# Four-layer transformer on eight cores: a third buffer for bias rows, and another order of two transfers on SyncE's queue

**Profiler page.** One profiled execution on the slowest core, in us unless ns is written; L12 is line 12 of the kernel. 1 busy time (PEld: TensorE's weight loads), 2 busy tenths in 40 slices (PEclk: granted clock), 3 DMA queues, 4 the chain that ended last, 5 costly groups with the idle time before them and its releaser, 6 DMA issues. The chain is left out here.

```text
span 879.4 us, 18197 instructions; the slowest of 8 cores (872.3 to 879.4 us)
## 1 busy us (share of the span) xinstructions
PE 755.2 (86%) x6665; PEld 436.8 (50%) x6665; DVE 612.5 (70%) x1064; ACT 567.0 (64%) x1129; POOL 288.6 (33%) x467
## 2 busy tenths in 40 slices
PE   4699999999995368989999999999739969999857
PEld 2363333333334125555555555555427747777645
DVE  3577888888715738877888888886146748888834
ACT  4648877877783353777888888888615645555412
POOL 1550000000000163344544554452101148777400
PEclk9899999999997676989999999999959979999959
DMA  2211454454100354775668766753000132221100
GB/s 62 94 52 46 131 125 135 140 168 126 57 15 0 122 177 116 225 199 173 190 199 229 208 190 193 237 167 111 12 13 21 27 96 69 58 60 53 30 1 6
DMA packets 117362, 95.24 MB, mean 108 GB/s; under 512 B 20945, under 2 KB 104889, under 8 KB 117273
## 3 DMA queue, kind: packets, MB, share of 16 engines
q1 hardware_dynamic: 113129, 92.79, 36.4%
q10 hardware_dynamic: 4144, 1.30, 0.7%
HBM read 56.18 MB, written 37.52 MB: 107 GB/s over the span
## 5 line engine op out<-in xcount | busy, mean ns | idle before, releaser
L1310 DVE TENSOR_REDUCE l_att_negmax<-psum 128x1 f32<-128x1024 f32 x128 | 156.7, 1225 | 46.3 <-PE psum L1218 46.0
L1366 ACT ACTIVATE l_att_probsT<-psum 128x512 f32<-128x512 f32 x256 | 148.7, 597 | 39.7 <-PE psum L1240 38.0
L757 DVE TENSOR_REDUCE l_att_negmax<-psum 128x1 f32<-128x1024 f32 x128 | 156.8, 1225 | 4.4
L820 ACT ACTIVATE l_att_probsT<-psum 128x512 f32<-128x512 f32 x156 | 94.1, 606 | 19.4 <-PE psum L617 19.0
L1240 PE MATMUL psum<-l_att_qb,l_att_kb 75*128 75x512 bf16 x256 | 97.5, 384 | 0.5 <-ACT l_att_probsT L1366 0.3
L755 DVE TENSOR_TENSOR psum<-psum,l_att_bias 128x256 f32<-128x256 f32 (+1 forms) x128 | 52.7, 412 | 58.0 <-PE psum L593 37.4
L1256 PE MATMUL psum<-l_att_probsT,l_att_v 128*32 128x256 f32 x1024 | 81.6, 391 | 0.3 <-issue 0.2
L1218 PE MATMUL psum<-l_att_ka,l_att_qa 72*128 72x512 bf16 x256 | 76.5, 380 | 0.6 <-ACT l_h L1043 0.6
L2564 ACT ACTIVATE l_probs<-psum,l_negmax 128x1024 f32<-128x1024 f32 x32 | 35.7, 1115 | 56.5 <-DVE l_negmax L2443 56.5
L832 ACT ACTIVATE l_att_windows<-psum,l_att_negmax 128x256 f32<-128x256 f32 (+1 forms) x128 | 60.0, 469 | 12.6 <-DVE l_att_negmax L757 12.5
L608 PE MATMUL psum<-ident,l_att_windows 128*128 128x128 f32 x256 | 58.6, 290 | 8.8 <-DMA l_att_q<-l_att_max_rows 4.5
(11 more groups left out here) (406 smaller groups left out, 1624.3 us busy)
## 6 DMA issues: line engine op xcount, KB each, us to landing
l_att_bias<-l_bias_scratch SPq DMA_DIRECT2D x32, 512.0 KB, 7.1
l_band_scratch<-l_att_windows SPq DMA_DIRECT2D x32, 512.0 KB, 5.0
l_bias_scratch<-l_att_bias_rows SPq DMA_DIRECT2D x16, 512.0 KB, 7.2
l_att_band<-l_band_scratch SPq DMA_DIRECT2D x16, 512.0 KB, 5.7
l_bias_scratch<-l_fill SPq DMA_DIRECT2D x8, 384.0 KB
l_band_scratch<-l_fill SPq DMA_DIRECT2D x8, 384.0 KB
l_att_qa<-l_q_dram SPq DMA_DIRECT2D x16, 144.0 KB
l_att_ka<-l_k_dram SPq DMA_DIRECT2D x16, 144.0 KB
```

Of the source, the lines that this page charges most:

```text
L757: nc.vector.tensor_reduce(negmax[head % 2][:, u:u + 1], flat, AX.X, ALU.max, negate=True).then_inc(maxed, 1)
L820: nc.scalar.activation(probsT[n % NP][:, half * CH:(half + 1) * CH], turned_bank[half], ACT.Exp).then_inc(probs_ready[half], 1)
L1310: nc.vector.tensor_reduce(negmax[j][:, u:u + 1], score_bank[s % 2].rearrange("p a n -> p (a n)"), AX.X, ALU.max, negate=True).then_inc(max ...
L1366: nc.scalar.activation(probsT[s % NP][:, h * CH:(h + 1) * CH], turned_bank[h], ACT.Exp).then_inc(probs_ready[h], 1)
```

**Timings so far.**

- time, median of 3 runs: 889.59 us (889.21 to 891.77)
- the profiled execution's own time: 881.18 us
- its span (slowest of 8 cores): 879.4 us (872.3 to 879.4)
- busy over the span: PE 86%, DVE 70%, ACT 64%, POOL 33%
- granted clock of TensorE, mean of core 0: 0.932
- copies into the rows of maxima, first and last of 16: start at 346.1 and 611.6 us
- issues of the next head's keys in one head: 523.65 and 524.42 us
- store of bias rows, issue to landing: 7.2 us median, 512 KB
- gather of the band from 515 to 541 us: 6.1 us to landing, 512 KB

**Reference program.**

```python
dist = r[None, :] - r[:, None]
idx = jnp.clip(dist, -MRP, MRP) + MRP        # MRP = 64
rk, rv = embK[idx], embV[idx]
logits = jnp.einsum('bhqd,bhkd->bhqk', q, k) + jnp.einsum('bhqd,qkd->bhqk', q, rk)
w = jax.nn.softmax(logits, axis=-1)
out = jnp.einsum('bhqk,bhkd->bhqd', w, v) + jnp.einsum('bhqk,qkd->bhqd', w, rv)
```

**Patch.**

`bias_rows` gets a third buffer (NR = 3), and every user of it takes the buffer of `head % NR`. ScalarE's copy of the first half of a head now waits for the adds of three heads earlier, in place of two; its wait on the store of two heads earlier goes, as those adds come after that head's spread, which itself waits for its store. On SyncE's queue the issue of the rows of maxima moves ahead of the two issues of the next head's keys, with its wait.

```diff
-    NQS, NKS, NB, NW, NP = 5, 4, 3, 3, 5
+    NQS, NKS, NB, NW, NP, NR = 5, 4, 3, 3, 5, 3
...
-        bias_rows = [c.sb(ctx, f"{tag}_bias_rows{j}", [P, UT, P], F32) for j in range(2)]
+        bias_rows = [c.sb(ctx, f"{tag}_bias_rows{j}", [P, UT, P], F32) for j in range(NR)]
...
             for head in range(HB + 1):
+                if head > 0:
+                    place_max(head - 1)
                 if 0 < head < HB - 1:
                     keys(head + 1)
                 if head > 0:
-                    place_max(head - 1)
                     gather_band(head - 1)
...
-                rows = bias_rows[head % 2]
+                rows = bias_rows[head % NR]
...
                     if x == 0:
-                        after(act, bias_stored, 16 * (head - 1))
-                        after(act, bias_filled, 2 * (head - 1))
-                    nc.scalar.activation(bias_rows[head % 2][:, 4 * x:4 * x + 4, :], ...
+                        after(act, bias_filled, 2 * (head - NR + 1))
+                    nc.scalar.activation(bias_rows[head % NR][:, 4 * x:4 * x + 4, :], ...
```

More of the change, by code:

```diff
@@ L423, in store_bias @@
                         sp.wait_ge(bias_loaded[(head - 2) % NB][half], 16 * ((head - 2) // NB + 1))
-                sp.dma_start(rel["bias_rows"][head % 2], bias_rows[head % 2][:, :, :]).then_inc(bias_stored, 16)
+                sp.dma_start(rel["bias_rows"][head % 2], bias_rows[head % NR][:, :, :]).then_inc(bias_stored, 16)
             def skew_bias(head):
@@ L513, in fill_bias @@
                 pool.wait_ge(bias_loaded[j][half], 16 * (head // NB + 1))
-                nc.gpsimd.tensor_tensor(bias[j][:, us, 0:P], bias[j][:, us, 0:P], bias_rows[head % 2][:, us, :], ALU.add)                    .then_inc(bias_filled, 1)
+                nc.gpsimd.tensor_tensor(bias[j][:, us, 0:P], bias[j][:, us, 0:P], bias_rows[head % NR][:, us, :], ALU.add)                    .then_inc(bias_filled, 1)
             def mask_left(head, half):
@@ L852, in keep_chore @@
                     if x == 0:
-                        after(act, bias_stored, 16 * (head - 1))
-                        after(act, bias_filled, 2 * (head - 1))
-                    nc.scalar.activation(bias_rows[head % 2][:, 4 * x:4 * x + 4, :], side_bank.rearrange("p (u x) -> p u x", u=4), ACT.Copy)\
+                        after(act, bias_filled, 2 * (head - NR + 1))
+                    nc.scalar.activation(bias_rows[head % NR][:, 4 * x:4 * x + 4, :], side_bank.rearrange("p (u x) -> p u x", u=4), ACT.Copy)\
                         .then_inc(side_freed, 1)
```

**Effect.** The edit cost 1.1% of the run time.

The changed kernel takes 899.86 us, the median of 5 runs (899.31 to 901.24); the kernel before, run beside it, 889.21 us. The ratio is 1.0114 with a 95% interval of 1.0069 to 1.0158, so the change costs about 10 us. The forecast was 876.6 us and a range of 867 to 885 us. Medians here are of all executions of a kernel, ratios only of those in which neither die ran slow, so the two need not agree exactly.

A forecast was written before the change was run, and what follows sets the result against it. TensorE was taken to set the pace in the second layer's attention; of two waits worth 18.6 + 11.2 = 29.8 us, 13 us were to pass: 889.6 - 13 = 876.6 us, range 867 to 885 us.

The forecast's parts named there:

- a landing of 6.1 us leaves over 2 us for the band: Second layer's attention: the band's gather, issued at 528.38 and read by TensorE at 537.08, keeps over 2 us behind the keys.
- The other way out that it named: Band and skewed bias land behind the keys, TensorE or GpSimd waits about 1 us more per head: 893 us; slower 0.06.
- the keys themselves are needed only three steps after the maxima: On SyncE's queue, the next head's keys may go behind the maxima, being needed only three steps later; about 1.4 us issue.
- both waits vanish: ScalarE's wait for GpSimd's add, 18.6 us in 14 times, and TensorE's for the rows of maxima, 11.2 in 13, go.
- 13 us of them pass: Of the two waits' 29.8 us in the second layer's attention, 13 us shorten the kernel; the rest partly becomes other waits.
- The wait for the maxima: TensorE waits for the 6 KB rows of maxima, issued behind two transfers of keys: 11.2 us in 13 times.
- The ceiling: Most the change could save in the second layer's attention, both waits added: 18.6 + 11.2 = 29.8 us.

**Why the prediction was wrong.**

**What cost the time.** The new order on SyncE's queue makes the kernel slower: TensorE now waits for transfers that stand behind the keys' bytes. With the order changed alone, and two buffers as before, the ratio to the kernel before was 1.0104 (1.0071 to 1.0136), that of the whole change 1.0114 (1.0069 to 1.0158). The keys of the next head, 288 KB, had been moving while the queue waited for the maxima. Put behind that wait, they stand ahead of the gather of the band, the skewed bias and the query. With the whole change kept but the keys' transfers cut to an eighth of their bytes from the fifth head on, in as many issues, the ratio was 0.9836 (0.9802 to 0.9870); the later heads then work with stale keys, so this prices the bytes and is no kernel to use. The same cut in the kernel before gave 0.9896 (0.9792 to 1.0000). With the whole change, all bytes, and the keys issued earlier, behind the store of bias rows of the head before, it was 0.9840 (0.9799 to 0.9881).

The Trainium skill, in "DMA: Bandwidth & Descriptors", section "Queues, rings and completion order", says that on each DMA engine the descriptors of a ring are consumed in ring order. The landings here agree: on core 0 the band's gather took 8.1 us with the keys ahead of it in full, 5.7 us in the old order, and 4.6 us in the new order with the keys cut (medians of 16).

**That a landing of 6.1 us leaves over 2 us for the band: the step that failed.** The slack was computed rightly: the gather was issued at 528.38 us and its data first used at 537.08 us, and 537.08 - 528.38 - 6.1 = 2.6 us. But the issue and the landing both move with the change. On core 0 the gather is issued 2.39 us after the maxima in place of 0.84 (one head of each kernel), which is 1.55 us, and lands 8.1 - 5.7 = 2.4 us later after its issue, since it finds 288 KB ahead of it. Together 3.95 us, 1.35 us over the slack; TensorE's wait for the band on that core is 18.9 us in 14 heads, also about 1.35 us a time. That the two agree so closely is luck: on the other cores it waited 8.1 to 16.8 us in all. The forecast charged the keys with their issue and not with their bytes, and took a landing time that was measured without them in front. The other way out that it named, a wait of about 1 us in each head for the band or the skewed bias behind the keys, did come, at 899.9 us and not 893; it was given too small a chance. What it did not name is the query, which stands behind the keys too and had no term in the sum: on the slowest core TensorE waited 15.3 us in 11 heads for it, and 8.1 us in 8 for the band.

**That the keys themselves are needed only three steps after the maxima: no help.** No wait for keys appears on any core. What is hurt are the transfers behind them, on core 0 18.9 us for the band and 5.4 us for the query on TensorE. GpSimd waits 21.4 us for the skewed bias there; what that wait costs by itself no run shows.

**The clock adds to it on the slowest core.** Core 0 had a granted clock of 1.00 from 400 to 540 us and lost time there all the same. On core 3, which ended last, TensorE waited about as long for the band and the query (23.4 us in all, against 24.3), but the second layer's attention took 283.7 us from the first to the last head, against 275.1 us on core 0. Its clock from 470 to 540 us was 0.88, against 0.98 before the change. It was 0.50, the lower level (1.2 GHz), from 476 to 488 us, after a wait of 2.85 us for a query that ended at 477.00 us. In all five executions of the changed kernel the slowest core had a mean clock of 0.915 to 0.923, where that of the profiled execution before had 0.932. How many of the 10 us are the clock's, and whether the wait caused the drop, no run tells.

**That both waits vanish: right.** ScalarE's 18.6 us for the add of two heads earlier and TensorE's waits for the maxima are both at zero on core 0 of the changed kernel.

**That 13 us of them pass: wrong for the change as it stands.** With the third buffer alone the ratio was 0.9986 (0.9935 to 1.0037), no gain that can be told. On core 0 the weight loads' wait for the copied bias rows fell from 12.2 us in 13 heads to 3.3 us in 12. But the maxima still stood behind the keys, and TensorE's matmuls waited 9.3 us in 10 heads for them, where they had waited 4.5 us in 4, and 5.0 us for a query, where it had been 1.1 us. That fits a first wait which had been covering the later ones. With both waits gone and the keys out of the way the gain was 1.6%, about 14 us. That this is near the 13 us of the forecast is luck: it is another kernel, with the keys in a place that the forecast did not have. No run moved the keys there with two buffers, so how much of the 1.6% needs the third buffer is open.

**The wait for the maxima was read too large.** The 11.2 us in 13 times that the forecast took for it add two records of the same stall, one of the weight load and one of the matmul behind it: the load's idle time of 1.23 us and the matmul's of 0.96 us end together at 532.96 us. Of the load alone it is 6.7 us in 9 heads, of the matmul alone 4.5 us in 4. The ceiling was thus nearer 18.6 + 6.7 = 25 us, not 29.8.

**What to carry to other kernels.**

A wait on a queue that issues in order is also a free slot: what stands ahead of it moves while nothing else does. Before a transfer is moved behind such a wait, look at the DMA share in that slot, and charge the transfer's bytes, not only its issue, to everything that stands behind it. A landing time read from a trace holds for the transfers that were in front of it then. When two waits follow each other in each head, removing the first alone may only lengthen the second. The metric is the slowest core: before a wait is priced on one core, look at the others, for which transfer is waited for, and at what clock, differed from core to core here.

**What the runs showed of the hardware.**

- The issue of a transfer on SyncE's queue isn't a constant. In the heads compared, the store of windows took 0.36 us before the change and 2.36 us after it, and the two skewed loads together 2.00 us and 3.68 us. Busy DMA engines alone don't make it long: their share was 1.03 from 497 to 498 us, when the issue of 0.36 us began. With the new order and the keys' bytes cut, all seven stores of windows issued from 440 to 500 us took 0.36 us. So the long issues went with the keys' bytes ahead of them; by what mechanism no run shows.
- In the changed kernel the DMA engines had a share of 0.01 for 492 to 494 us and 0.29 for 494 to 496 us, although the first transfer of keys was issued at 492.50 us. The work of these transfers began some time after their issue, so the hole is wider than the queue's wait for the maxima.
- The Trainium skill, in "Perfetto Trace Analysis", section "DMA Instruction — HWDGE (DVE, Sync)", says that the recorded time of such an instruction leaves out the movement of the data. The trace agrees: the gather's issue lasts 0.39 us and its data land 8.1 us after it.
- The loss is not the clock's alone: core 0 ran at a granted clock of 1.00 from 400 to 540 us both before and after, and lost time there too. From 540 to 600 us it had 0.94, where it had 1.00 before.
- On core 3 of the changed kernel the granted clock was 0.50 (1.2 GHz) from 476 to 488 us. TensorE had been busy for 0.15 of the 2 us from 474 to 476 us, while it waited for a query.
